# One power of 32 columns in place of two of 16 in the delta rule of a hybrid layer

## What was changed

GpSimd raises all 32 columns of `ss` to the power in one instruction and signals once. VectorE waits for that signal before the keys, and its second wait, before the queries, is gone.

```diff
             def delta(b):
                 for _ in range(len(DELTA_PACE) - 1):
                     yield
-                for g in (1, 0):
-                    pool.wait_ge(b_ss, 1)
-                    heads_of = slice(g * BH, (g + 1) * BH)
-                    pool.tensor_tensor(ssr[:, :].rearrange("p (t g) -> p t g", g=2 * BH)[:, :, heads_of],
-                                       ss[:, :].rearrange("p (t g) -> p t g", g=2 * BH)[:, :, heads_of],
-                                       mhalf[:, 0:NT * BH].rearrange("p (t g) -> p t g", g=BH),
-                                       ALU.pow).then_inc(b_rn, 1)
+                pool.wait_ge(b_ss, 1)
+                pool.tensor_tensor(ssr[:, :], ss[:, :], mhalf[:, 0:2 * NT * BH], ALU.pow).then_inc(b_rn, 1)
 
                 pool.wait_ge(b_trs, 1)
...
                 dve.tensor_copy(vk[:, :, BD:2 * BD], heads(kb)).then_inc(b_vk, 1)
-                dve.wait_ge(b_rn, 2)
                 for t in range(NT):
                     ins = dve.tensor_tensor(qn[:, t, :].rearrange("p (h d) -> p h d", d=BD),
```

## What the kernel has to compute

```python
def _l2norm(x):
    return x * jax.lax.rsqrt(jnp.sum(x * x, -1, keepdims=True) + 1e-06)

def _delta_rule_chunkwise(q, k, v, beta, chunk=32):
    q = _l2norm(q)                 # one norm for each token and head
    k = _l2norm(k)
    v = v * beta[..., None]
    kb = k * beta[..., None]
    ...
    att = jnp.where(tri, 0.0, -(kb @ jnp.swapaxes(k, -1, -2)))
    ...
```

## Baseline

| | |
|---|---|
| median of 3 runs | 1108.39 us (1102.06 to 1108.69) |
| profiled execution: time, span | 1101.93 us, 1100.5 us |
| TensorE matmul busy (PE) | 839.0 us (76%) |
| VectorE busy (DVE) | 541.3 us (49%) |
| ScalarE busy (ACT) | 324.5 us (29%) |
| GpSimd busy (POOL) | 281.9 us (26%) |
| mean granted TensorE clock | 0.862 of full |
| chain that ended last, by engine | PE 51%, DVE 17%, issue 16%, POOL 6%, ACT 6% |

### Profiler output for the unedited kernel

The page is one execution under the profiler, slowest core; times in us unless marked ns, Lnnn a source line. Parts: engine busy times, 40 slices in busy tenths (PEclk is TensorE's granted clock), DMA queues, the critical chain, the costliest instruction groups (busy, mean ns, idle before and its releaser), DMA issues.

```text
span 1100.5 us, 19010 instructions
## 1 busy us (share of the span) xinstructions
PE 839.0 (76%) x7817; PEld 601.6 (55%) x7898; DVE 541.3 (49%) x1783; ACT 324.5 (29%) x538; POOL 281.9 (26%) x256
## 2 busy tenths in 40 slices
PE   2464896786895598587898579778789578898697
PEld 1442675465563376465656357646656456555475
DVE  2436343477335643248635544447833458634333
ACT  1414332233131433132213333323313123313132
POOL 4401000199001100049601010009900129700100
PEclk9556899789996699878998679988999679999599
DMA  8000000000000000000000000000000000000000
GB/s 233 2 1 0 1 2 1 0 2 2 1 1 1 0 1 1 12 1 1 3 1 1 1 1 1 1 10 1 3 1 1 0 1 1 3 1 2 10 1 11
DMA packets 13433, 8.75 MB, mean 8 GB/s; under 512 B 2993, under 2 KB 12833, under 8 KB 13345
## 3 DMA queue, kind: packets, MB, share of 16 engines
q1 hardware_dynamic: 9184, 5.41, 1.8%
q10 hardware_dynamic: 4160, 2.10, 0.8%
HBM read 6.45 MB, written 1.05 MB: 7 GB/s over the span
## 4 chain that ended last, share of the span: by engine, by line
PE 51%; DVE 17%; issue 16%; POOL 6%; ACT 6%; SPq 2%; POOLq 1%; DVEq 0%; ACTq 0%
PE bank L805 16%; PE bank L905 5%; PE bank L782 3%; DVE acc L1180 3%; PE bank L783 3%; POOL scratch L510 3%; PE bank L967 2%; PE bank L781 2%; ACT h L570 2%; PE bank L752 2%; PE bank L976 2%; PE bank L946 2%; PE bank L993 2%; POOL scratch L507 2%; PE bank L851 1%
## 5 line engine op out<-in xcount | busy, mean ns | idle before, releaser
L805 PE MATMUL bank<-W,h 128*128 128x128 f32 x2048 | 284.2, 293 | 51.9 <-DVE acc L1180 45.9
L805 PEld LDWEIGHTS bank<-W,h 128*128 128x128 f32 x2048 | 264.1, 204 | 97.0 <-issue 78.9
L570 ACT ACTIVATE h<-bank,b1c 128x512 f32<-128x512 f32 x256 | 172.4, 687 | 395.6 <-PE bank L783 389.6
L1180 DVE SCALAR_TENSOR_TENSOR acc<-bank,comb,acc 128x128 f32<-128x128 f32 x480 | 134.8, 343 | 128.2 <-PE bank L805 127.8
L455 POOL TENSOR_TENSOR ssr<-ss,mhalf 128x8 f32<-128x8 f32 (+1 forms) x8 | 18.2, 2276 | 437.1 <-DVE ss L1112 437.1
L510 POOL TENSOR_TENSOR scratch<-scratch 128x512 f32<-128x512 f32 x88 | 117.6, 1336 | 7.3
L782 PE MATMUL bank<-xl,W1h 128*128 128x512 bf16 x249 | 101.9, 409 | 7.2 <-issue 5.0
L783 PE MATMUL bank<-xh,W1l 128*128 128x512 bf16 x253 | 102.1, 404 | 0.4
L781 PE MATMUL bank<-xh,W1h 128*128 128x512 bf16 x185 | 77.5, 419 | 0.2
L905 PE MATMUL bank<-WC,xT 128*128 128x384 f32 x128 | 62.1, 645 | 11.0 <-issue 6.0
L507 POOL TENSOR_SCALAR scratch<-vT,firl 128x512 f32<-128x512 f32 x80 | 64.8, 810 | 0.0
(11 more groups left out here) (251 smaller groups left out, 1122.8 us busy)
## 6 DMA issues: line engine op xcount, KB each, us to landing
W<-in_L_ffn_W ACTq DMA_DIRECT2D x4, 512.0 KB, 10.9
h<-in_L_ffn_W SPq DMA_DIRECT2D x1, 1024.0 KB, 5.4
TT<-in_L_ffn_W SPq DMA_DIRECT2D x1, 1024.0 KB, 7.6
out<-X SPq DMA_DIRECT2D x4, 256.0 KB, 2.3
Wf<-in_L_attn_b_W_fuse SPq DMA_DIRECT2D x1, 512.0 KB, 3.8
Wq<-in_L_attn_a_Wq SPq DMA_DIRECT2D x1, 64.0 KB, 8.9
Wk<-in_L_attn_a_Wk SPq DMA_DIRECT2D x1, 64.0 KB, 6.1
Wv<-in_L_attn_a_Wv SPq DMA_DIRECT2D x1, 64.0 KB, 6.1
```

The source lines that it names most:

```text
L570: act.activation(h[:, e % 2, m, :], FH[m][:, :], ACT.Gelu, bias=b1c[:, e * HH + m:e * HH + m + 1]).then_inc(f_h, 1)
L805: mm = pe.matmul(tile(FY, t), tile(h[:, d % 2, m, :], t), W2[:, d, m, :], start=m == 0, stop=m == HH - 1)
L1180: ins = dve.scalar_tensor_tensor(acc[:, t, :] if d < E - 1 else xt(b, t), tile(FY, t), comb[:, t, d:d + 1], acc[:, t, :], ALU.mult, ALU.add)
```

## On the chip

Slower: a run takes 1.4% more time than it did.

| | median us | range | ratio to the kernel before, 95% interval |
|---|---|---|---|
| before (4 runs) | 1107.14 | 1102.06 to 1108.69 | |
| one power of 32 (4 runs) | 1121.32 | 1118.31 to 1127.17 | 1.0143 [1.0088, 1.0197] |

The change makes the kernel 1.4% slower by the ratio, which goes by all the runs; the medians are 14.2 us (1.3%) apart. The profiled execution took 1127.17 us, its span is 1125.7 us.

A forecast was written before the change was run, and what follows sets the result against it. The prediction took TensorE to bound the stretch, held up by queries on VectorE. A delay of 1.7 us a block, four blocks, 6 to 7 us less a little from the clock, gave 1113 us, range 1104 to 1119 us.

The forecast's parts named there:

- TensorE goes dry at the queries, so a late query delays it one for one: In each of four delta blocks TensorE runs dry at the key and query transposes; query delay on VectorE passes on fully.
- the clock would give a little back: TensorE's granted clock, at its lower level there, may give back a little of the 6 to 7 us delay.
- The cost of the power: On GpSimd, 0.159 us a column and 0.37 us fixed, so 32 columns take about 5.46 us.
- The wait for the second power vanishes: VectorE's 0.78 us wait before the queries goes, so they start at about 225.7 instead of 224.18, 1.5 us later.
- The taps slow VectorE a little more: GpSimd's taps begin under the key scaling and add up to 0.8 us, partly won back at the queries.
- The sum: Delay of 1.7 us a block over four blocks, 6 to 7 us; 1113 us expected, 0.4% above the median before.
- The case named as unlikely: Taps stretch keys, beta product and copy all together; a block loses 3 us, 12 us in all, about 1120 us.

## Afterwards

### Why the prediction was wrong

The measured cause, outright: the single power lets the keys be scaled only when GpSimd is done with it, and at that moment GpSimd starts the FIR taps, which then stretch every VectorE instruction between the power and the queries. With the taps held back until the queries are scaled, the kernel with one power is 0.45% slower than the kernel before (1.0045); with the taps free it is 1.43% slower. So about two thirds of the loss (0.98 of 1.43 points) is the company of the taps, with the clock that it costs, and one third is the later result. The traces say much the same at the first 32x32 matmuls of the mixer: in the four blocks together they start 24.1 us later after the power than before, and with the taps held 6.1 us later. The shares are rough, for the two ratios are of two sessions, and holding the taps took 0.54% off the kernel before as well (0.9946). With the taps held in both kernels the change still costs about 1.0%: some 6 us of it is at those matmuls, and the rest comes later in the turn, where TensorE's clock differs (below).

- **TensorE goes dry at the queries, so a late query delays it one for one.** Right in kind, and too mild. It holds for a delay only: before, the experts' matmuls ended 7.35 us after the power and the queries 7.90 us, nearly level, and when the queries came 0.8 us sooner (taps held, two powers) the mixer's matmuls came no sooner. After, TensorE stood 3.04 us for them and then went on at a mean of 0.62 of full clock for 4.4 us, most of it at the lower level (0.50), where it had run at 1.00. The prediction hoped for the opposite, that the clock would give a little back. With 20 needless transposes in the wait the clock stayed at 1.00 and the mixer's next matmuls came 1.6 us sooner in three of the four blocks. The Trainium skill (TensorE: Matmul & The Clock Gate, part 1 on the clock gate) says that the array's clock is set by how busy TensorE has been recently. The trace agrees: 0.62 behind the idle wait, 1.00 behind the filled one.
- **The cost of the power.** The prediction put it at 5.46 us from 8 and 16 columns; it took 5.80 us. The keys started 2.5 us later (5.83 us after the power began, 3.31 before), forecast 2.3.
- **The wait for the second power vanishes.** Right: 0.78 us came back.
- **The taps slow VectorE a little more.** This is the step that failed. The prediction saw the query scaling at 1.73 us beside taps and the key scaling at 0.90 us without, put "up to 0.8 us" on the keys, partly won back at the queries, and left the product and the copy between them as they were; that all of them would be stretched it named only as an unlikely case. But the taps go on for some 50 us, so nothing is won back: the four instructions went from 3.75 to 6.52 us, the copy alone from 0.43 to 1.38 and the queries from 1.73 to 2.36. The term is 2.8 us a block and not a few tenths; with the taps held back the four took 2.91 us. The sum of the step, 2.5 later, 0.8 won, 2.8 stretched, is 4.5 us a block, and the trace shows 4.45.
- **The sum.** Forecast 1.7 us a block and 1113 us; in the trace a block lost 6.0 us, 4.45 up to the queries and 1.6 by the clock. The case named as unlikely, all instructions stretched and about 1120 us, is what happened, at 1121.32 us. That its time fits so well is partly luck: it priced a block at 3 us and not 6.0, and left out the clock. Between the medians there are 14.2 us, 3.5 a block; the trace after is of the slowest of the four runs.
- **Was the form of the instruction to blame?** No: with both powers of 16 kept, and VectorE made to wait for both before the keys, the kernel was 1.61% slower than before.

On the port, the Trainium skill (SBUF — State Buffer, section "SBUF: two separate sides") says that VectorE instructions in a two-port mode, or with two inputs in SBUF beside a GpSimd instruction that reads SBUF, contend with GpSimd for a shared port pair, and that the one that comes second fully blocks until the other instruction is done. The copy beside a tap fits: the tap's add ran from 227.40 to 228.98 us, the copy of 0.43 us began at 227.89 and ended at 229.27. The power reads SBUF too, and it does not fit: before, the keys were scaled (two inputs in SBUF) while GpSimd was in its second power, from 221.25 to 224.15 us, and took 0.90 us, the same as with GpSimd idle. So it matters which GpSimd instruction is beside them, and not only that there is one. Why the power leaves VectorE alone is not shown.

What stays open: the profiled spans differ by 25.2 us, the medians by 14.2. The profiled execution before is quicker than the four timed ones, the one after is the slowest of its four. The traces show one place where such a difference arises: the stretch from the first 32x32 matmuls to the solve, in which VectorE eliminates beside the taps, with experts' matmuls between its steps. It took 28.4 to 28.6 us in three blocks of the changed kernel, at a mean granted clock of 0.88, and 26.4 us in one, at 1.00. With two powers and one wait for both it took 26.1 us in three blocks, at 0.93, and 28.4 in one, at 0.88; with two powers and the taps held, 24.7 to 25.0 in three, at 1.00, and 27.7 in one, at 0.88. So TensorE falls to its lower level there in some blocks and not in others, and this moves the time by about 2 to 3 us a block. All that holding the taps gained in the kernel before arose in this stretch: at the solve its four blocks were 11.2 us ahead in sum, and at the first 32x32 matmuls not at all. What lets the clock fall in one block and not in another was not tried.

### What to carry to other kernels

Before two instructions are merged, look at what the first result alone releases, and at what the engine does next. Here half a power came 2.5 us sooner, and its second half kept GpSimd on work that did not disturb VectorE while it scaled the keys, formed the product with beta and copied it (0.90, 0.69 and 0.43 us). And when a background task has slack (the taps ended some 12 us before their reader), try holding it back behind the short critical chain on the neighbouring engine. In the changed kernel one such wait brought 1.0% back, most of it on that chain. In the kernel before it took 0.5% off, but not on that chain: the first 32x32 matmuls came no sooner, and the gain came later in the turn, where VectorE was disturbed less and TensorE kept its upper clock level.

### What the runs showed of the hardware

- GpSimd's power took 1.640 us for 8 columns, 2.912 for 16 and 5.802 for 32 of 128 partitions. From 16 to 32 a column costs 0.181 us, more than the 0.159 from 8 to 16.
- VectorE beside GpSimd's taps: four 128x128 products with two inputs in SBUF 1.72 to 2.37 us instead of 0.90; a 128x512 copy 1.38 instead of 0.43. Beside GpSimd's power the products were not slowed (0.90).
- The taps lose too, but less: 119.4 us for the 88 adds instead of 117.6.
- A wait of 3.04 us on TensorE was followed by a mean granted clock of 0.61 to 0.62 over the next 4.4 to 4.5 us in all four blocks, first the lower level (0.50), then the upper. With one power and the taps held, waits of 2.31 and 0.61 us, with two short bouts of transposes, went with 0.59 over the 4 us from the second wait on. A wait of 0.88 us behind the filler was followed by 1.00.
